# First attention: raw scores taken ahead of the image tokens' softmax steps, and a third buffer for them

## Chip, cores and metric

The kernel runs on one core of one Trainium2 chip. The metric is device time in microseconds (us). The engines are called TensorE (PE in the profile), VectorE (DVE), ScalarE (ACT), GpSimd (POOL) and SyncE (SP).

## What is computed

Two layers act on an input x of 4 batch elements, 512 rows and 160 columns, with a context of 77 tokens of width 256 for each element. The change lies in the first attention of the first layer, which has 20 heads of 8 columns. Of the 77 tokens 73 are text and the last 4 (NIP) are image tokens:

```python
q = heads(x @ W_q)
probs_t = softmax(q @ k_text * scale)            # 73 text tokens
text_out = probs_t @ v_text
attn_scores = q @ k_ip * scale                   # 4 image tokens: the raw scores
qsem = l2norm(probs_t @ text_ehs)
sem = qsem @ l2norm(ip_ehs)
fused = attn_scores + 0.5 * sem
probs_ip = softmax(fused) * spatial_mask
out = (text_out + probs_ip @ v_ip) @ W_out + b_out + x
```

The second layer follows: self-attention with 20 heads of 64, cross-attention to the context, and a gated feed-forward part. It is most of the kernel's time and the change doesn't touch it.

## The kernel before

Every engine has its instructions in an order written out by hand; engines wait for one another by semaphores (`need_at(signal, n)`), and each engine's queue is in order. There is no planner.

The first attention makes four passes b = 0 to 3, one for each batch element, of 20 slots u = 0 to 19, one for each head (`first_slot`, one function for each engine). In slot u TensorE forms head u's product of the exponentials with a Gram matrix (`gram_rows`, L1534), and VectorE multiplies that with the exponentials (`weighted_gram`, L1023). Other work is spread over the slots by the `if` lines. Pass b finishes element b - 1 and prepares element c = b + 1 meanwhile: `past` says that there is an element before, `after` that there is one to come. Pass 0 has only the second kind, pass 3 only the first, passes 1 and 2 have both.

Three pieces of that other work meet around slot 11:

- Natural scores of element c. TensorE computes the scores with query rows on the partitions for one 128-row tile i at a time (`natural_scores`, L1571), in slots 11, 14, 15 and 16, into PSUM banks 0 to 3. VectorE's `take_natural(c, i)` takes the row maximum over the text tokens (L1110) and copies the raw scores of the image tokens out (L1111) into `ip_s[c]`, which frees the banks.
- The image tokens' softmax of element b - 1. VectorE's `ip_scores(b - 1, k)` has five steps on a 128x320 tile: k = 0 (L1064) and k = 1 (L1069) form the semantic part, k = 2 (L1072) adds the raw scores from `ip_s[b - 1]`, k = 3 (L1074) takes the maximum and k = 4 (L1076) subtracts it. Each waits for the one before. ScalarE's exponential (`ip_exps`, slot 13) and VectorE's `ip_probs` (slots 14 and 15) follow.
- Transposed scores of element b. In slot 12 TensorE, behind `gram_rows` and `turn_heads` (L1584), runs `scores0(b, 4)` (L1518, L1520), the last lane group, into the same banks 0 to 3. It waits until `take_natural(c, 0)` has emptied them:

```python
if j == NG - 1 and element(b + 1):
    need_at(nat0_taken, RT * (b + 1) + 1)
```

In slot 13 VectorE takes the extra rows (`take_extra`, L1032 to L1038), which TensorE needs in slot 14 ahead of `ip_values` and the next natural scores. GpSimd meanwhile inverts norms (L587), spreads the Gram matrix (L572, L575) and splits later weights into leading parts and rests (`split_job`, L543 to L554).

`ip_s` has two buffers in the `ksum` room for elements 0 to 2, so element 2 shares one with element 0, and a room in `w0_room` for element 3.

Of the kernel before, what the change touches and what calls it, by code (L numbers as in the profile page):

```python
# [14 lines left out]
ALU = mybir.AluOpType  # L15
# [4 lines left out]
BANK = 512  # L20
B, S, C = 4, 512, 160
E = 256
NT = 77
NIP = 4
NTX = NT - NIP
H = 20
# [6 lines left out]
RT = S // P  # L33
# [8 lines left out]
GH = TAIL // D0  # L42
NG = H // GH
# [19 lines left out]
def build(nc, t):  # L63

    ctx = ExitStack()
    with ctx:
        def sb(name, shape, dt=F32):
            return ctx.enter_context(nc.sbuf_tensor(name, shape, dt))
# [4 lines left out]
        def sig(name):  # L73
            return Signal(sem(name))
# [58 lines left out]
        vals = sb("vals", [P, RT, INNER])  # L133
# [42 lines left out]
        ring = [prob[:, 0, :], prob[:, 1, :], probT[:, :, :].rearrange("p c q -> p (c q)")]  # L176
        room = ksum[:, :, :].rearrange("p h q -> p (h q)")
        flat_w0 = w0_room[:, :, :, :].rearrange("p s k n -> p (s k n)")
        ip_s = [room[:, 320 * (i % 2):320 * (i % 2) + 320].rearrange("p (h k) -> p h k", k=NIP) for i in range(B - 1)]
        ip_s.append(flat_w0[:, 0:320].rearrange("p (h k) -> p h k", k=NIP))  # L180
        ip_p = [room[:, 640:960].rearrange("p (h k) -> p h k", k=NIP)] * (B - 1)
        ip_p.append(flat_w0[:, 320:640].rearrange("p (h k) -> p h k", k=NIP))
        flatT = probT[:, :, :].rearrange("p c q -> p (c q)")
# [30 lines left out]
        def qrep(b, j):  # L214
            return slots[NG * (b % 2) + j]
# [77 lines left out]
        ip_step = sig("ip_step")  # L293
# [77 lines left out]
        def element(b):  # L371
            return 0 <= b < B
# [541 lines left out]
        def _(v):  # L914
# [20 lines left out]
            def need_at(s, n):  # L935
                v.wait_ge(s.handle, n)
# [119 lines left out]
            def ip_scores(b, k):  # L1056
                per_head = [P, RT * H, NIP]
                p = ip_p[b]
                if k == 0:
                    need_at(q_rn_ready, b + 1 if b < B - 1 else B - 1 + RT)  # L1060
                    need_at(ip_rn_ready, 1)
                    if 0 < b < B - 1:
                        need_at(a0n_ready, b)
                    nc.vector.tensor_tensor(p, sx[:, b % 2, :, 1:], q_rn[:, :].unsqueeze(2).broadcast_to(per_head),  # L1064
                                            ALU.mult).then_inc(ip_step.up(), 1)
                    return
                need_at(ip_step, 4 * b + k)
                if k == 1:
                    nc.vector.scalar_tensor_tensor(p, p, SEM_SCALE, ip_rn[:, b:b + 1, :].broadcast_to(per_head),  # L1069
                                                   ALU.mult, ALU.mult).then_inc(ip_step.up(), 1)  # L1070
                if k == 2:
                    nc.vector.tensor_tensor(p, p, ip_s[b], ALU.add).then_inc(ip_step.up(), 1)  # L1072
                if k == 3:
                    nc.vector.tensor_reduce(mx4[:, :], p, X, ALU.max).then_inc(ip_step.up(), 1)  # L1074
                if k == 4:
                    nc.vector.tensor_tensor(p, p, mx4[:, :].unsqueeze(2).broadcast_to(per_head),  # L1076
                                            ALU.subtract).then_inc(ip_ready.up(), 1)
# [22 lines left out]
            def take_natural(b, i):  # L1100
                need_at(nat0_mm, RT * b + i + 1)
                if b and i == 0:
                    need_at(m0_tr, b)
                if b == B - 1 and i == 0:
                    need_at(prep_mm, B)
                if 2 <= b < B - 1 and i == 0:
                    need_at(ip_step, 4 * (b - 2) + 3)
                s0 = scores[:, 0:4, 0:NG * KT].rearrange("p r (j k) -> p r j k", j=NG)
                to = nmx[:, i, :].rearrange("p (r x) -> p r x", r=GH)[:, :, 0:NG]
                nc.vector.tensor_reduce(to, s0[:, :, :, 0:NTX], X, ALU.max, negate=True).then_inc(dve.up(), 1)  # L1110
                nc.vector.tensor_copy(ip_s[b].rearrange("p (i r j) n -> p i r j n", i=RT, r=GH)[:, i, :, :, :],  # L1111
                                      s0[:, :, :, NTX:NT]).then_inc(nat0_taken.up(), 1)

            def lane_rest(out, one, leading, need, n, mask, done):
# [46 lines left out]
            def first_slot(b, u):  # L1161
                after, past = element(b + 1), element(b - 1)
                c = b + 1
                weighted_gram(b, u)
                if past and u == 0:
                    take_extra(b - 1, 3, bank[7])
                if after and u == 1:
                    need_at(x_hi, 2 * c + 1)
                    nc.vector.tensor_tensor(n_lo[:, c % 2, :], bank[7], n_hi[:, c % 2, :].bitcast(F32), ALU.subtract)\
                        .then_inc(x_done.up(), 1)  # L1170
                if past and u == 2:
                    take_extra(b - 1, 4, bank[7])
                if past and u == 3:
                    sem_norms(b - 1, bank[7])
                if after and u == 3:
                    need_at(x_hi, 2 * c + 2)
                    nc.vector.tensor_tensor(n_tail[P // 2:, c % 2, :], bank[6][P // 2:, :],
                                            n_tail[P // 2:, c % 2, :].bitcast(F32), ALU.subtract).then_inc(x_done.up(), 1)
                if u in (4, 8, 13):
                    take_extra(b, (4, 8, 13).index(u), bank[7])  # L1180
                if after and u in (5, 6, 7, 9, 10):
                    j = (5, 6, 7, 9, 10).index(u)
                    lane_rest(qrep(c, j), bank[7], qrep(c, j), q0_hi, NG * c + j + 1, 0, q0_ready)
                if after and u == 8:
                    vip_columns(c)
                if past and u == 10:
                    ip_scores(b - 1, 0)
                if past and u == 11:
                    ip_scores(b - 1, 1)
                    ip_scores(b - 1, 2)  # L1190
                if after and u == 11:
                    take_natural(c, 0)
                if past and u == 12:
                    ip_scores(b - 1, 3)
                if past and u == 13:
                    ip_scores(b - 1, 4)
                if after and u == 14:
                    take_natural(c, 1)
                if past and u in (14, 15):
                    ip_probs(b - 1, 2 * (u - 14))  # L1200
                    ip_probs(b - 1, 2 * (u - 14) + 1)
                if after and u in (15, 16):
                    take_natural(c, u - 13)
                if past and u in (18, 19):
                    add_first(b - 1, u - 18, bank[7])

                if b == B - 2 and u == 17:
                    v.wait_ge(rest_in, 16 * len(rest_loads))
                    for z in (gain, shift):
                        for r in range(1, REP):  # L1210
                            last = nc.vector.tensor_copy(z[r * TAIL:(r + 1) * TAIL, 1:, 1], z[0:TAIL, 1:, 1])
                    last.then_inc(scales_spread, 1)
                    v.wait_ge(scales_spread, 1)
                    statistics(0, 0)
                    statistics(0, 1)
                if b == B - 2 and u == 18:
                    statistics(0, 2)
                    statistics(0, 3)
                if b == B - 1:
                    if u == 0:  # L1220
                        norm_rows(0, 0)
                        norm_rows(0, 1)
                    if u in (1, 5, 6, 7):
                        i = (1, 5, 6, 7).index(u)
                        norm_columns(0, i, bank[7])
                        if i < 2:
                            norm_rows(0, i + 2)
                    if u == 9:
                        query_rest(0)
                    if u == 11:  # L1230
                        add_bias(0)
                    if u == 14:
                        query_rest(1)
                        need_at(s0_mm, 2 * NG * B)
                        nc.vector.memset(mrow[:, :].bitcast(F32), 0.0)
                        nc.vector.memset(ones_r[:, :].bitcast(F32), 1.0).then_inc(ones_ready, 1)
                        v.wait_ge(ones_ready, 1)
                    if u == 15:
                        key_rest(0)
                    if u == 17:  # L1240
                        key_rest(1)
                    if u >= 16:
                        row_max(0, u - 16)
# [126 lines left out]
            for g in range(G + 4):  # L1370
                b, p = divmod(g, PAIRS)
# [101 lines left out]
            for n in range(1, B * FT):  # L1473
                b, f = divmod(n, FT)
# [779 lines left out]
```

## Time and profile before

| | |
|---|---|
| Median of 3 runs | 1252.99 us (1250.91 to 1253.5) |
| Profiled execution | 1252.52 us, span 1250.8 us |
| Mean granted TensorE clock | 0.973 of full speed |
| TensorE matmul busy | 1160.8 us, 93% of the span |
| VectorE busy | 793.7 us, 63% |
| ScalarE busy | 496.1 us, 40% |
| GpSimd busy | 495.9 us, 40% |
| Chain that ended last | TensorE 80%, VectorE 11%, issue 5%, ScalarE 3% |

The span runs from the first to the last instruction of the profiled execution; its own time holds what lies around it. The chain that ended last is followed back from the last instruction, at each step to what released it, and its shares say how much of the span each engine held up. Busy shares are means over stages of different kinds, so the rows below are read stretch by stretch.

### The profile page before, as it was taken

Reading aid. Unit: us, or ns where it says so; the run is one execution under the profiler, and the core shown is the slowest. Engines: PE = TensorE matmul, PEld = TensorE weight load, DVE = VectorE, ACT = ScalarE, POOL = GpSimd, SP = SyncE. Lnnn points to the kernel's source line nnn. Section 1 sums busy time; section 2 is a strip of 40 time slices with the busy share of each in tenths; the row PEclk is TensorE's granted clock in tenths of the full one; section 3 lists DMA queues with packets and bytes.
Section 4 is the critical chain, followed back from the end, with each engine's and each line's share of the span. In section 5 each row is a group of like instructions: output and inputs, shape, how many; then the busy total and the mean of one; then the engine's idle time right before and its main releaser. Section 6 shows DMA issues by size and latency. Waiting matters only on the chain.

```text
span 1250.8 us, 19053 instructions
## 1 busy us (share of the span) xinstructions
PE 1160.8 (93%) x7508; PEld 729.3 (58%) x7508; DVE 793.7 (63%) x1543; ACT 496.1 (40%) x723; POOL 495.9 (40%) x288
## 2 busy tenths in 40 slices
PE   6789888889999999999999999999988999998898
PEld 5334443355556665556655566555565676776677
DVE  5454657676776566655667555675218877878584
ACT  2446454444444333443344432344224435343211
POOL 5425362408744444443445546444403333122000
PEclk9699898899999999999999999999998999999899
DMA  6010101000000000000000000002000000000001
GB/s 136 1 44 1 43 1 53 1 1 1 1 2 1 1 1 1 1 21 2 1 1 1 22 1 1 1 1 85 1 24 12 12 12 1 1 1 1 1 11 32
DMA packets 17718, 16.68 MB, mean 13 GB/s; under 512 B 4427, under 2 KB 15071, under 8 KB 17631
## 3 DMA queue, kind: packets, MB, share of 16 engines
q1 hardware_dynamic: 15200, 13.84, 4.1%
q10 hardware_dynamic: 2431, 1.63, 0.5%
q8 instruction: 61, 1.00, 0.3%
q14 instruction: 26, 0.21, 0.1%
HBM read 14.15 MB, written 1.31 MB: 12 GB/s over the span
## 4 chain that ended last, share of the span: by engine, by line
PE 80%; DVE 11%; issue 5%; ACT 3%; DMA 1%; POOL 0%; SPq 0%; POOLq 0%; DVEq 0%; ACTq 0%
PE scores L1898 10%; PE scores L1858 9%; PE scores L1492 5%; PE scores L1534 4%; PE scores L1840 4%; PE scores L2078 4%; PE scores L1931 4%; PE scores L1862 3%; PE scores L1923 3%; PE scores L1493 3%; PE scores L1494 3%; PE scores L1495 3%; PE scores L2156 3%; PE scores L2144 3%; PE scores L1909 3%
## 5 line engine op out<-in xcount | busy, mean ns | idle before, releaser
L1260 DVE TENSOR_REDUCE nmax<-scores 128x2 f32<-128x1024 f32 x160 | 195.2, 1220 | 57.0 <-PE scores L1840 56.8
L833 ACT ACTIVATE prob<-scores 128x1024 f32<-128x1024 f32 x108 | 105.7, 1026 | 169.0 <-PE scores L1862 169.0
L620 POOL TENSOR_TENSOR ksum<-prob 128x1024 f32<-128x1024 f32 x27 | 64.9, 2402 | 239.2 <-PE scores L1909 198.0
L672 ACT ACTIVATE attnT<-scores 13x512 f32<-13x512 f32 (+2 forms) x142 | 83.7, 589 | 186.1 <-PE scores L1898 91.7
L644 POOL TENSOR_TENSOR prob<-prob,inv 128x616 f32<-128x616 f32 x40 | 50.8, 1269 | 194.2 <-DVE inv L1409 194.2
L1898 PE MATMUL scores<-prob,vals 128*64 128x512 f32 x432 | 104.0, 602 | 0.0
L833 ACT ACTIVATE probT<-scores 128x1024 f32<-128x1024 f32 x52 | 51.0, 1026 | 84.5 <-PE scores L1862 84.5
L1840 PE MATMUL scores<-k_hi,q_hi 64*128 64x512 f32 x320 | 72.3, 446 | 2.2 <-DVE nmax L1260 1.2
L1858 PE MATMUL scores<-q_hi,k_hi 64*128 64x512 f32 x320 | 64.9, 399 | 7.4 <-issue 6.7
L620 POOL TENSOR_TENSOR ksum<-probT 128x1024 f32<-128x1024 f32 x13 | 31.3, 2406 | 93.9 <-PE scores L1909 93.9
L1862 PE MATMUL scores<-mrow,ones_r 64*128 64x512 f32 x320 | 65.2, 401 | 3.0 <-DVE mrow L1266 3.0
L624 POOL TENSOR_TENSOR ksum<-ksum,prob 128x1024 f32<-128x1024 f32 x27 | 64.3, 2383 | 5.0 <-ACT prob L833 3.0
L627 POOL TENSOR_TENSOR ksum<-ksum,prob 128x1024 f32<-128x1024 f32 x27 | 64.8, 2399 | 2.1
L672 ACT ACTIVATE heads_room<-scores 128x512 f32<-128x512 f32 x60 | 35.9, 598 | 75.0 <-PE scores L2156 48.9
L1858 PE MATMUL scores<-q_lo,k_hi 64*128 64x512 f32 x320 | 64.1, 393 | 0.0
L1858 PE MATMUL scores<-q_hi,k_lo 64*128 64x512 f32 x320 | 64.0, 393 | 0.0
L1023 DVE TENSOR_TENSOR probT<-scores,prob 73x512 f32<-73x512 f32 x60 | 40.9, 682 | 35.4 <-PE scores L1534 26.3
L1287 DVE TENSOR_TENSOR sums<-scores,sums 128x512 f32<-128x512 f32 x36 | 24.9, 692 | 57.2 <-PE scores L1909 57.2
L587 POOL TENSOR_TENSOR q_rn<-n2g,minus_half 128x20 f32<-128x20 f32 (+1 forms) x7 | 53.6, 7660 | 9.2 <-DVE n2g L1053 9.2
L1840 PEld LDWEIGHTS scores<-k_hi,q_hi 64*128 64x128 f32 x320 | 30.0, 184 | 46.7 <-issue 38.6
L1266 DVE CAST mrow<-scores 65x512 fp32r<-65x512 f32 x40 | 27.4, 685 | 45.8 <-PE scores L1870 45.5
L672 ACT ACTIVATE vals<-scores 128x512 f32<-128x512 f32 (+5 forms) x72 | 36.8, 511 | 41.6 <-PE scores L1814 15.2
(326 smaller groups left out, 2720.7 us busy)
## 6 DMA issues: line engine op xcount, KB each, us to landing
resid<-x ACTq DMA_DIRECT2D x4, 320.0 KB, 7.2
w2v<-L_xattn_a_wv SPq DMA_DIRECT2D x1, 1280.0 KB, 7.0
w2k<-L_xattn_a_wk SPq DMA_DIRECT2D x1, 1280.0 KB, 5.6
out<-attnT SPq DMA_DIRECT2D x4, 320.0 KB, 2.5
wo<-L_xattn_a_wo SPq DMA_DIRECT2D x1, 800.0 KB, 5.0
w2o<-L_xattn_a_wo SPq DMA_DIRECT2D x1, 800.0 KB, 7.2
w_room<-L_xattn_a_wq SPq DMA_DIRECT2D x2, 320.0 KB, 3.1
w_room<-L_xattn_a_wq SPq DMA_DIRECT2D x8, 80.0 KB, 3.0
```

The source lines that it names most:

```text
L587: nc.gpsimd.tensor_tensor(q_rn[:, lo:hi], n2g[:, lo:hi], minus_half[:, lo:hi], ALU.pow)\
L620: nc.gpsimd.tensor_tensor(total, a[:, 0:2 * BANK], a[:, 2 * BANK:4 * BANK], ALU.add)\
L624: nc.gpsimd.tensor_tensor(total, total, c[:, 0:2 * BANK], ALU.add).then_inc(ksum_step.up(), 1)
L627: nc.gpsimd.tensor_tensor(total, total, c[:, 2 * BANK:4 * BANK], ALU.add)\
L672: nc.scalar.activation(out, in_, ACT.Copy, scale=scale).then_inc(done.up(), 1)
L833: nc.scalar.activation(ring[(2 * g + c // 2) % 3][:, half:half + 2 * BANK], two, ACT.Exp)\
L1260: nc.vector.tensor_reduce(nmax[:, g % 2, i, 0:D1 + 1:D1], scores[:, 0:2, :], X, ALU.max, negate=True)\
L1492: mm(out, w[0][:, c], n_hi[:, n, :], start=True, stop=False)
L1840: last = mm(bank[h], q_hi[half, g % QK, i * P:(i + 1) * P], k_hi[half, g % QK, :], start=True, stop=True)
L1858: mm(out[h], k[half, g % QK, keys_c], q[half, g % QK, :], start=(n == 0), stop=False)
L1862: last = mm(out[h], ones_r[half, :], mrow[half, :], start=False, stop=True)
L1898: last = mm(bank[6][half, :], vals[:, c, (2 * p + h) * D1:(2 * p + h + 1) * D1], ring[(2 * g + c // 2) % 3][:, at:at + BANK], start=(c == ...
```

## The change

VectorE's order in slots 11 and 12 is altered: `take_natural(c, 0)` stands ahead of step k = 1, and step k = 2 goes from slot 11 to slot 12, behind that slot's `weighted_gram`. For this, element 2's raw scores get a buffer of their own in a free part of `vals` (two halves of 160 elements a row apart), `ip_s` is addressed in two halves everywhere, and the wait that guarded the shared buffer is removed.

```diff
@@ -176,8 +176,10 @@
         ring = [prob[:, 0, :], prob[:, 1, :], probT[:, :, :].rearrange("p c q -> p (c q)")]
         room = ksum[:, :, :].rearrange("p h q -> p (h q)")
         flat_w0 = w0_room[:, :, :, :].rearrange("p s k n -> p (s k n)")
-        ip_s = [room[:, 320 * (i % 2):320 * (i % 2) + 320].rearrange("p (h k) -> p h k", k=NIP) for i in range(B - 1)]
-        ip_s.append(flat_w0[:, 0:320].rearrange("p (h k) -> p h k", k=NIP))
+
+        ip_s = [room[:, 320 * i:320 * i + 320].rearrange("p (a x) -> p a x", a=2) for i in range(2)]
+        ip_s.append(vals[:, 2:4, 2 * BANK:2 * BANK + 160])
+        ip_s.append(flat_w0[:, 0:320].rearrange("p (a x) -> p a x", a=2))
         ip_p = [room[:, 640:960].rearrange("p (h k) -> p h k", k=NIP)] * (B - 1)
         ip_p.append(flat_w0[:, 320:640].rearrange("p (h k) -> p h k", k=NIP))
         flatT = probT[:, :, :].rearrange("p c q -> p (c q)")
@@ -1069,7 +1071,8 @@
                     nc.vector.scalar_tensor_tensor(p, p, SEM_SCALE, ip_rn[:, b:b + 1, :].broadcast_to(per_head),
                                                    ALU.mult, ALU.mult).then_inc(ip_step.up(), 1)
                 if k == 2:
-                    nc.vector.tensor_tensor(p, p, ip_s[b], ALU.add).then_inc(ip_step.up(), 1)
+                    halves_p = p.rearrange("p (a h) k -> p a (h k)", a=2)
+                    nc.vector.tensor_tensor(halves_p, halves_p, ip_s[b], ALU.add).then_inc(ip_step.up(), 1)
                 if k == 3:
                     nc.vector.tensor_reduce(mx4[:, :], p, X, ALU.max).then_inc(ip_step.up(), 1)
                 if k == 4:
@@ -1103,12 +1106,11 @@
                     need_at(m0_tr, b)
                 if b == B - 1 and i == 0:
                     need_at(prep_mm, B)
-                if 2 <= b < B - 1 and i == 0:
-                    need_at(ip_step, 4 * (b - 2) + 3)
                 s0 = scores[:, 0:4, 0:NG * KT].rearrange("p r (j k) -> p r j k", j=NG)
                 to = nmx[:, i, :].rearrange("p (r x) -> p r x", r=GH)[:, :, 0:NG]
                 nc.vector.tensor_reduce(to, s0[:, :, :, 0:NTX], X, ALU.max, negate=True).then_inc(dve.up(), 1)
-                nc.vector.tensor_copy(ip_s[b].rearrange("p (i r j) n -> p i r j n", i=RT, r=GH)[:, i, :, :, :],
+                tile = ip_s[b][:, i // 2, i % 2 * H * NIP:(i % 2 + 1) * H * NIP]
+                nc.vector.tensor_copy(tile.rearrange("p (r j n) -> p r j n", r=GH, j=NG),
                                       s0[:, :, :, NTX:NT]).then_inc(nat0_taken.up(), 1)
 
             def lane_rest(out, one, leading, need, n, mask, done):
@@ -1185,12 +1187,12 @@
                     vip_columns(c)
                 if past and u == 10:
                     ip_scores(b - 1, 0)
+                if after and u == 11:
+                    take_natural(c, 0)
                 if past and u == 11:
                     ip_scores(b - 1, 1)
+                if past and u == 12:
                     ip_scores(b - 1, 2)
-                if after and u == 11:
-                    take_natural(c, 0)
-                if past and u == 12:
                     ip_scores(b - 1, 3)
                 if past and u == 13:
                     ip_scores(b - 1, 4)
```

## Rows read from the trace of the kernel before

**Rows 1.** TensorE's timeline in pass 1: start, duration, engine, line, operation; idle before.

```profile
128.97 0.40 PE L1571 MATMUL scores<-krep,q_lo 32*128 32x78 f32 x8
...
130.26 0.60 PE L1584 MATMUL scores<-ident,attnT 128*128 128x128 f32 x4
133.53 0.80 PE L1518 MATMUL scores<-k_lo,krep 32*128 32x512 f32 x4 [2.66 <-DVE ksum L1111]
```

**Rows 2.** TensorE's timeline in pass 2.

```profile
187.83 0.60 PE L1584 MATMUL scores<-ident,a0n_odd 128*128 128x128 f32 x4
190.88 0.77 PE L1518 MATMUL scores<-q_lo,krep 32*128 32x512 f32 x4 [2.45 <-DVE w_room L1111]
```

**Rows 3.** VectorE's timeline in pass 1.

```profile
128.73 0.68 DVE L1023 TENSOR_TENSOR probT<-scores,prob 73x512 f32<-73x512 f32 x1
129.33 0.47 DVE L1069 SCALAR_TENSOR_TENSOR ksum<-ksum,ip_rn 128x320 f32<-128x320 f32 x1
129.84 1.59 DVE L1072 TENSOR_TENSOR ksum<-ksum 128x320 f32<-128x320 f32 x1
131.56 1.68 DVE L1110 TENSOR_REDUCE attnT<-scores 128x20 f32<-128x1460 f32 x1
133.15 0.23 DVE L1111 COPY ksum<-scores 128x80 f32<-128x80 f32 x1
...
133.90 0.47 DVE L1074 TENSOR_REDUCE mx<-ksum 128x80 f32<-128x320 f32 x1
...
141.90 1.68 DVE L1110 TENSOR_REDUCE attnT<-scores 128x20 f32<-128x1460 f32 x1 [0.54 <-PE scores L1571]
```

**Rows 4.** VectorE's timeline in passes 2 and 3.

```profile
186.31 0.68 DVE L1023 TENSOR_TENSOR probT<-scores,prob 73x512 f32<-73x512 f32 x1
...
188.93 1.67 DVE L1110 TENSOR_REDUCE attnT<-scores 128x20 f32<-128x1460 f32 x1
...
198.02 1.68 DVE L1110 TENSOR_REDUCE attnT<-scores 128x20 f32<-128x1460 f32 x1 [0.58 <-PE scores L1571]
...
250.03 0.69 DVE L1023 TENSOR_TENSOR probT<-scores,prob 73x512 f32<-73x512 f32 x1 [1.13 <-PE scores L1534]
```

**Rows 5.** TensorE's timeline in pass 0.

```profile
78.86 0.50 PE L1518 MATMUL scores<-q_lo,krep 32*128 32x512 f32 x4 [0.97 <-DVE ksum L1111]
```

**Rows 6.** VectorE's timeline in pass 0.

```profile
82.28 0.26 DVE L1032 RECIPROCAL inv<-scores 128x16 f32<-128x16 f32 x1 [0.90 <-PE scores L1555]
...
82.57 0.29 DVE L1038 TENSOR_TENSOR attnT<-scores,inv 128x128 f32<-128x128 f32 x1
...
84.44 1.68 DVE L1110 TENSOR_REDUCE attnT<-scores 128x20 f32<-128x1460 f32 x1 [0.61 <-PE scores L1571]
```

**Rows 7.** Stretches: length, busy time of each engine, then PEclk (granted clock), DMA share, GB/s.

```profile
88.50:89.00 0.50, 0.00 (x0) 0.00 (x0) 0.50 (x3) 0.41 (x1) 0.00 (x0) 0.56 0.00 0
132.50:133.00 0.50, 0.00 (x0) 0.00 (x0) 0.50 (x1) 0.00 (x0) 0.50 (x1) 0.93 0.00 0
...
140.00:152.00 12.00, 9.55 (x91) 4.74 (x89) 10.16 (x17) 4.62 (x9) 0.00 (x0) 1.00 0.07 20
...
190.50:191.00 0.50, 0.12 (x4) 0.15 (x5) 0.50 (x3) 0.00 (x0) 0.42 (x2) 0.96 0.00 0
204.50:205.00 0.50, 0.50 (x9) 0.45 (x6) 0.26 (x1) 0.00 (x0) 0.00 (x0) 0.61 0.00 0
```

**Rows 8.** GpSimd's timeline in passes 0 and 1.

```profile
76.88 1.41 POOL L572 COPY attnT<-gram 73x1460 f32<-73x1460 f32 x1 [14.05 <-ACT gram L672]
...
129.27 1.82 POOL L572 COPY vals<-gram 73x1460 f32<-73x1460 f32 x1 [0.81 <-ACT gram L672]
...
133.08 1.55 POOL L550 TENSOR_TENSOR wq_lo<-w2o,wq_hi 128x640 fp32r<-128x640 f32 x1
```

**Rows 9.** Two source lines: operation, count, durations in ns (min/median/max), starts.

```profile
L1069 DVE SCALAR_TENSOR_TENSOR w_room<-w_room,ip_rn x1: 2529/2529/2529, 356.7 to 356.7; 128x320 f32<-128x320 f32 x1
...
L1072 DVE TENSOR_TENSOR ksum<-ksum x3: 493/1586/1586, 129.8 to 246.0; 128x320 f32<-128x320 f32 x3
```

## The prediction

> **What bounds the kernel now.** I read the chain of waits first, then TensorE's own timeline around the two places the diff touches, then VectorE's and GpSimd's timelines beside it, and last the clock in half-microsecond stretches. From this point of the kernel on the order is serial: pass b of the first attention hands to pass b+1, and pass 3 to the second attention, and TensorE is the engine the chain returns to. So a microsecond of TensorE's idle time here reaches the end, unless something else is then late.
>
> In pass 1, slot 12, TensorE has its head turns done at 130.26 + 0.60 = 130.86 and starts `scores0` only at 133.53, after 2.66 us of idle put down to VectorE's copy at L1111 [rows 1]. Pass 2 repeats it: done at 188.43, start at 190.88, 2.45 us idle [rows 2]. VectorE's rows say why. The natural scores were in PSUM at 128.97 + 0.40 = 129.37 [rows 1], and VectorE was free of slot 11's weighted Gram product at 128.73 + 0.68 = 129.41, but it then did the image-token steps k = 1 (0.47) and k = 2 (1.59) and began the maximum at 131.56 [rows 3]. Pass 0, which has no earlier element and so no image-token steps, is the control: there the same place costs 0.97 us of idle [rows 5].
>
> The second view is the clock. In pass 1 the granted clock falls to half (1.2 GHz) at about 133.0, while TensorE still stands, and in pass 2 at about 191.0 [rows 7]. The work behind the stall then runs slow: `scores0`'s first four matmuls take 0.80 and 0.77 us against 0.50 in pass 0 [rows 1, 2, 5].
>
> **The wait that goes.** After the change the maximum stands directly behind the Gram product. Its start is the later of the two times above: about 129.42 in pass 1, and 186.31 + 0.68 = 186.99 in pass 2 [rows 4]. From its start to `scores0` it took 133.53 - 131.56 = 1.97 and 190.88 - 188.93 = 1.95 us [rows 1 to 4], which the change leaves alone. So `scores0` starts at 131.39 and 188.94: 2.14 + 1.94 = 4.08 us earlier. What is late next is still VectorE's copy, but by little: TensorE is ready at 130.86 and 188.43, so some 0.5 us of idle stay. The removed semaphore wait was behind its own producer on the same queue, so it costs and gives nothing; the third buffer only makes the new order legal (a 160-element half read at a stride, 320 elements as before). Passes 0 and 3 have no swap. In pass 3 step k = 2 goes behind the next Gram product, where VectorE waits 1.13 us for TensorE one slot later [rows 4], against a step of 0.49 [rows 9]: nothing, and 0.5 us without that cover.
>
> **The clock that comes back.** I price it by the same code at different clocks, from `scores0` to the maximum of slot 14: 84.44 - 78.86 = 5.58 us in pass 0 [rows 5, 6], 141.90 - 133.53 = 8.37 in pass 1 [rows 1, 3], 198.02 - 190.88 = 7.14 in pass 2 [rows 2, 4]. The excess is 2.79 + 1.56 = 4.35 us. With 0.5 us of idle, less than pass 0's 0.97 at full speed, I take it all back.
>
> It isn't free of a return. Waits of the same passes further on (slots 15 and 16, the maxima of the other row tiles behind the softmax's last steps) stay as they are. Pass 0 loses the clock there at 88.5 and pass 2 at 204.6; pass 1 alone keeps it, over 140 to 152, having been slow just before [rows 7]. I let pass 1 now lose it there too, at the price of the shorter fall, 1.56 us; the bounds are 0 and 2.79.
>
> **The steps that move.** Steps k = 1 (pass 1 and 2, now behind the maximum) and k = 2, k = 3 (now in slot 12) land later, in a stretch where GpSimd is splitting weights. A step with both inputs in SBUF pays for that: k = 2 takes 0.49 in the pass where GpSimd is idle and 1.59 in the two where it runs [rows 9], ending about 0.34 us after GpSimd's copy ends (129.27 + 1.82 = 131.09) [rows 3, 8]. So one meeting costs 1.10 us. Step k = 1 got there first and took 0.47; the copy then took 1.82 instead of pass 0's 1.41, so without it GpSimd's queue runs about 0.4 us earlier [rows 8].
>
> The Trainium skill has this as a rule: SBUF — State Buffer, section "Who interferes with whom", says a VectorE instruction with two SBUF inputs and a GpSimd instruction that reads SBUF exclude each other, and whoever comes second waits for the whole of the other. It speaks against the change, since each moved step becomes the second one. By the rule alone all three would wait in both passes, and the sum would be 2.3 us worse (1249.9) than with the value that the rows give below.
>
> How much reaches TensorE: in pass 1 the copy ends near 129.42 + (133.15 - 131.56) + 0.23 = 131.24. Behind it come k = 1, Gram product 12, k = 2, k = 3, Gram product 13, alone 0.47 + 0.68 + 0.49 + 0.47 + 0.68 = 2.79 us [rows 3, 9], to 134.03; the extra rows that follow are due at 131.39 + (82.28 - 78.86) = 134.81 [rows 5, 6]. That is 0.78 us of slack. Next, between the end of the extra rows (82.57 + 0.29 = 82.86) and the maximum of slot 14 (84.44) lie 1.58 us for k = 4 and a Gram product, 1.17 alone: 0.41 slack [rows 6]. The low end is 0 (every step gets in first, as k = 1 does in the trace). The high end is two meetings before the extra rows and one after: (2.20 - 0.78) + (1.10 - 0.41) = 2.1 us per pass. Against the queue moved up, k = 1 meets a short cast, k = 2 the subtraction at L550 (1.55 us [rows 8]) and k = 4 a later one of that kind, so I take 0.95, nearest the middle, twice: 1.9. Queued behind k = 4 is ScalarE's exponential and behind that its slot-14 copies, which TensorE needs only a slot later.
>
> **The sum.** -4.08 - 4.35 + 1.56 + 1.9 = -4.97 us, against the profiled execution's 1252.52 us (span 1250.8, the rest before and after it): 1247.55, so 1247.6. The profiled execution lies 0.47 us below the median of 1252.99. The faster and slower bounds below are 2.5 us either side of that median, 0.2%, about what this kernel's runs can tell from no change (they spread over 2.6 us).
>
> **The rivals.**
>
> Clean gain: no step meets GpSimd and no new fall comes. -4.08 - 4.35 = -8.4, so 1244.1. For it: k = 1's record. Against: pass 0's and pass 2's later falls [rows 7].
>
> The clock does not come back: the falls only move, to the waits of slots 13 to 16, and last as long. Then -4.08 + 1.9 = -2.2, so 1250.3. For it: pass 0 has no long stall in slot 12 and still falls at 88.5 [rows 7]; the 0.95 us per pass would be new idle time. Against: pass 2 falls at both places, so the two falls add up. TensorE: Matmul & The Clock Gate, Part 1, of the Trainium skill says the monitor runs free of the kernel's start, so that the moment of a change varies between runs; by that the falls of this one trace need not repeat, and the time would lie near this rival's in some runs and near the clean one's in others.
>
> No change: something other than VectorE holds `scores0`. It would be 1252.5. The idle time is put down to L1111 in both passes [rows 1, 2], so little speaks for it.
>
> Slower: the moved steps take GpSimd's turn so badly that slot 14 starts later than now. Place: k = 1, k = 2 and k = 4 in passes 1 and 2. Price: the worst meeting in the trace made a k = 1 step last 2.53 instead of 0.47, 2.06 us more [rows 9]. Three of those per pass less 1.19 slack are 5.0, twice 10.0; with the idle time back the clock stays as it is, and -4.08 + 10.0 = +5.9 gives 1258.4. It decides above 2.04 + 1.19 = 3.2 us of waiting per pass. Against: that meeting was with a longer GpSimd instruction of another stage, and the split's last 1.55 us.
>
> **How the numbers follow.** Forecast 0.58, clean 0.15, clock not back 0.20, no change 0.03, slower 0.04. The forecast and the clean case are faster by over 2.5 us, but for some 0.02 of the forecast's upper edge; of the third case, 2.2 us off the profile and 2.7 off the median, about a quarter. That gives 0.76 faster, 0.20 same, 0.04 slower. The range is 1243.8 to 1250.8: it takes in the clean case and most of the third, and leaves about 0.13 out.
>
> **What would show it.** Right: TensorE's idle before `scores0` in passes 1 and 2 near 0.5 us, its first matmuls at 0.50 us and the clock full through slots 12 and 13; step k = 2 behind the Gram product with a duration near 1.6; slot 14's maximum about 0.95 us later behind `scores0` than pass 0's 5.58; a fall in pass 1 near slot 16. Wrong: idle there still above 2 us, half clock in slots 12 and 13 as before, slot 14 more than 2 us late behind GpSimd, or a gain that some later wait (pass 3's query splits, the weights' transfers) takes back.

## The result and the profile after

| | before | after |
|---|---|---|
| Median of 6 runs each | 1252.36 us (1250.91 to 1253.5) | 1242.48 us (1240.38 to 1246.43) |
| Ratio of after to before, 95% interval | | 0.9926 [0.9911, 0.9942] |
| Profiled execution | 1252.52 us, span 1250.8 | 1246.15 us, span 1244.4 |
| Mean granted TensorE clock | 0.973 | 0.977 |

The kernel is 9.3 us faster by the ratio. The profiled execution is only 6.4 us faster than the one of before. That gap is a result too: executions of the changed kernel spread over 6 us, and a further seven (experiment 1) had a median of 1245.4.

TensorE's timeline of the changed kernel in slot 12 of pass 1, with the head turns in front of the wait, and of pass 2:

```profile
130.44 0.60 PE L1586 MATMUL scores<-ident,attnT 128*128 128x128 f32 x4
131.58 0.50 PE L1520 MATMUL scores<-k_lo,krep 32*128 32x512 f32 x4 [0.53 <-DVE vals L1113]
```

```profile
185.83 0.50 PE L1520 MATMUL scores<-q_lo,krep 32*128 32x512 f32 x4 [0.53 <-DVE w_room L1113]
```

Both waits fall to 0.53 us (2.66 and 2.45 before [rows 1, 2]), and the first four matmuls of `scores0` take 0.50 us in both, as in pass 0 [rows 5]. VectorE's timeline, pass 1 and then pass 2, shows the new order (line numbers are up to three higher than before):

```profile
128.93 0.68 DVE L1025 TENSOR_TENSOR probT<-scores,prob 73x512 f32<-73x512 f32 x1
129.60 1.68 DVE L1111 TENSOR_REDUCE attnT<-scores 128x20 f32<-128x1460 f32 x1
...
131.35 0.97 DVE L1071 SCALAR_TENSOR_TENSOR ksum<-ksum,ip_rn 128x320 f32<-128x320 f32 x1
...
132.84 0.47 DVE L1075 TENSOR_TENSOR ksum<-ksum 128x320 f32<-128x320 f32 x1
...
135.49 0.81 DVE L1079 TENSOR_TENSOR ksum<-ksum,mx 128x320 f32<-128x320 f32 x1
...
137.15 1.68 DVE L1111 TENSOR_REDUCE attnT<-scores 128x20 f32<-128x1460 f32 x1 [0.25 <-PE scores L1573]
```

```profile
183.85 1.68 DVE L1111 TENSOR_REDUCE attnT<-scores 128x20 f32<-128x1460 f32 x1
...
191.40 1.68 DVE L1111 TENSOR_REDUCE attnT<-scores 128x20 f32<-128x1460 f32 x1 [0.24 <-PE scores L1573]
```

The maximum (L1111) starts when the Gram product in front of it ends. From `scores0` to the maximum of slot 14 it is 137.15 - 131.58 = 5.57 us in pass 1 and 191.40 - 185.83 = 5.57 in pass 2, where it was 8.37 and 7.14 [rows 1 to 4]. That is pass 0's 5.58, to 0.01 us: in this order the steps that moved cost the path nothing. GpSimd's timeline beside it:

```profile
129.45 1.41 POOL L574 COPY vals<-gram 73x1460 f32<-73x1460 f32 x1 [0.79 <-ACT gram L674]
...
131.26 0.72 POOL L545 CAST wq_hi<-w2o 128x640 fp32r<-128x640 f32 x1
131.92 0.98 POOL L546 CAST wq_tail<-w2o 128x640 fp32r<-128x640 f32 x1
132.98 1.76 POOL L552 TENSOR_TENSOR wq_lo<-w2o,wq_hi 128x640 fp32r<-128x640 f32 x1
134.70 1.25 POOL L553 TENSOR_TENSOR wq_tail<-wq_tail,minus_hi 128x640 fp32r<-128x640 f32 x1
```

Its copy is back at 1.41 us, as in pass 0 [rows 8], since step k = 1 no longer gets in first. Step k = 1 (L1071) now lasts 0.97 instead of 0.47 [rows 3]: it ends 0.34 us after the cast's end at 131.98. Step k = 2 (L1075) lasts 0.47: it begins at 132.84, as the second cast (L546) ends, and gets in ahead of the subtraction (L552, 132.98). Step k = 4 (L1079) lasts 0.81, 0.33 more than before, and ends 0.35 us after the multiplication (L553) that it met. Not one of them pays 1.10 us.

Stretches of the changed kernel, with the granted clock as the third number from the right:

```profile
131.00:143.00 12.00, 9.07 (x77) 4.30 (x76) 11.08 (x22) 6.97 (x12) 6.48 (x6) 1.00 0.27 82
143.50:144.00 0.50, 0.50 (x13) 0.45 (x10) 0.23 (x2) 0.00 (x0) 0.00 (x0) 0.71 0.00 0
198.00:198.50 0.50, 0.50 (x5) 0.28 (x2) 0.39 (x1) 0.00 (x0) 0.00 (x0) 0.82 1.07 293
225.50:226.00 0.50, 0.37 (x2) 0.29 (x2) 0.47 (x2) 0.00 (x0) 0.50 (x1) 0.63 0.00 0
273.00:273.50 0.50, 0.50 (x8) 0.44 (x6) 0.50 (x1) 0.00 (x0) 0.00 (x0) 0.92 0.00 0
```

The clock is full from 131 to 143, and falls at 143.7, 198.3, 225.6 and 273.4. The slot-14 maximum of pass 1 comes at 137.15 instead of 141.90 (4.75 us earlier), that of pass 2 at 191.40 instead of 198.02 (6.62 earlier) [rows 3, 4]. The second attention's first cast of maxima comes 8.03 us earlier, but its second one only 6.51, behind the fall at 273.4; from there to the end the two traces keep that distance to 0.2 us.

### The profile page after: what moved, and what is told of

The parts are those of the page before. It is cut to its first block, busy times and chain, and to the rows that moved or that the text cites. A ratio compares the mean times of both kernels' runs of the same rounds, so it can differ in the third digit from the quotient of the medians.

```text
span 1244.4 us, 19053 instructions
## 1 busy us (share of the span) xinstructions
PE 1158.9 (93%) x7508; PEld 729.6 (59%) x7508; DVE 792.9 (64%) x1543; ACT 497.1 (40%) x723; POOL 496.2 (40%) x288
## 4 chain that ended last, share of the span: by engine, by line
PE 80%; DVE 11%; issue 5%; ACT 3%; DMA 0%; POOL 0%; SPq 0%; POOLq 0%; DVEq 0%; ACTq 0%
PE scores L1900 10%; PE scores L1860 9%; PE scores L1494 5%; PE scores L1536 4%; PE scores L1842 4%; PE scores L2080 4%; PE scores L1933 4%; PE scores L1864 3%; PE scores L1925 3%; PE scores L1495 3%; PE scores L1496 3%; PE scores L1497 3%; PE scores L2158 3%; PE scores L2146 3%; PE scores L1911 3%
```

## The experiments

Each was timed against the kernel before on its own chip (1251.8 us median in the runs of experiments 1 to 4, 1252.1 in those of 5 to 8).

**1. The changed kernel again.** No edit.

> The changed kernel unaltered, for a second trace and for the spread of its times. Theory 1 (wait plus clock): the gain is 4.1 us of wait and 4.4 us of clock in passes 1 and 2, everywhere, and what differs between executions is where TensorE's clock falls further on; slots 12 to 14 of passes 1 and 2 repeat to 0.1 us (idle before scores0 0.53, scores0 to the maximum of slot 14 5.58), and a faster execution shows fewer or shorter falls behind slot 15. Rival (wait alone): the clock's falls cost nothing that lasts, and a faster execution differs by waits, at the same number of falls.

Measured: 1245.4 us median of 7 (1241.26 to 1246.3), ratio 0.9947 [0.9928, 0.9967]. This trace's span is 1239.7, 4.7 us below the other trace of the same code. Its clock, stretch by stretch:

```profile
139.00:139.50 0.50, 0.50 (x1) 0.29 (x2) 0.50 (x2) 0.00 (x0) 0.00 (x0) 0.54 0.65 200
145.00:268.00 123.00, 107.28 (x626) 54.23 (x624) 87.85 (x195) 64.27 (x96) 44.77 (x17) 1.00 0.05 14
...
268.50:269.00 0.50, 0.50 (x7) 0.41 (x6) 0.11 (x1) 0.23 (x1) 0.00 (x0) 0.75 0.00 0
```

From 145 to 268 the clock never leaves full speed, where the first trace fell twice, near slot 16 of pass 2 (198.3) and in pass 3 (225.6). What the change itself touches repeats: idle before `scores0` 0.54, to the slot-14 maximum 136.23 - 130.66 = 5.57. Of the 4.7 us, 131.58 - 130.66 = 0.92 lie ahead of it already; the rest lies behind it. Passes 2 and 3, counted from the first weighted Gram product of one pass to that of the next (pass 3 to its last), are 1.1 and 1.5 us shorter without their falls. In pass 1 the clock falls in both, at 143.7 and at 139.0, and yet from this pass's `scores0` to that of pass 2 it is 54.25 us in the first trace and 52.80 in the second (52.67 in experiment 4, without a fall there): the one fall costs 1.6 us, the other 0.1. Theory 1 holds for what differs, falls that come in one execution and not in another; what one of them costs also depends on where it comes. The Trainium skill's statement, that the clock monitor runs free of the kernel's start (TensorE: Matmul & The Clock Gate, Part 1), agrees with these two traces of one program.

**2. The wait kept, the clock kept up.** Against the kernel before; the results of the extra matmuls aren't read.

```diff
+                if past and after and u == 12:
+                    for _ in range(11):
+                        mm(bank[7], w0q[0][:, 0:P], n_hi[:, c % 2, :], start=True, stop=True)
                 if past and u in (12, 16):
                     turn_heads(b - 1, (12, 16).index(u), bank[7])
```

> The kernel before, with eleven extra 128x512 matmuls (2.6 us, result unused) on TensorE in slot 12 of passes 1 and 2, in the time in which it stands. The wait stays whole, the clock should stay full. Theory 1: scores0 starts as late as before (within 0.2 us), its first matmuls take 0.50 us, scores0 to the slot-14 maximum is 5.6 us in both passes, and 3 to 4.4 us are gained (some given back by a fall near slot 16 of pass 1): about 1248.5. Rival (wait alone): no change, 1252.4.

Measured: 1248.19 us (1243.64 to 1251.4), ratio 0.9974 [0.9959, 0.9989]. TensorE's timeline in pass 1 and VectorE's maxima:

```profile
129.95 3.13 PE L1767 MATMUL scores<-n_hi,w0q_hi 128*128 128x512 f32 x11
...
133.65 0.51 PE L1518 MATMUL scores<-k_lo,krep 32*128 32x512 f32 x4
```

```profile
131.68 1.68 DVE L1110 TENSOR_REDUCE attnT<-scores 128x20 f32<-128x1460 f32 x1
...
139.23 1.68 DVE L1110 TENSOR_REDUCE attnT<-scores 128x20 f32<-128x1460 f32 x1 [0.58 <-PE scores L1571]
```

`scores0` starts at 133.65, still released by the late maximum (131.68), yet its matmuls take 0.51 us and the slot-14 maximum follows after 139.23 - 133.65 = 5.58 us instead of 8.37 (in pass 2 also 5.58, instead of 7.14). Extra work that nobody reads makes the kernel 3.3 us faster by the ratio. The rival is out: the clock is a gain of its own, and the stall costs more than its length.

**3. Only step k = 2 moved.** Against the changed kernel:

```diff
-                if after and u == 11:
-                    take_natural(c, 0)
                 if past and u == 11:
                     ip_scores(b - 1, 1)
+                if after and u == 11:
+                    take_natural(c, 0)
```

> The changed kernel with step k = 1 put back ahead of the first natural scores; only step k = 2 goes behind the Gram product. Theory 1: the scores are taken 0.4 to 0.5 us later than in the changed kernel, idle before scores0 is 1.0 us in passes 1 and 2, as in pass 0, the clock stays full there, and the time is 0.8 to 1.0 us above the changed kernel's. Rival (wait alone): the same 0.8 to 1.0 us. A rival on the clock: 1.0 us of idle already loses it, and the time is 3 to 5 us above the changed kernel's.

Measured: 1244.8 us (1243.59 to 1249.63), ratio 0.9953 [0.9938, 0.9967]: not told apart from the changed kernel. TensorE's `scores0` in both passes, and VectorE in pass 1:

```profile
130.16 0.51 PE L1520 MATMUL scores<-k_lo,krep 32*128 32x512 f32 x4 [0.85 <-DVE vals L1113]
...
183.32 0.50 PE L1520 MATMUL scores<-q_lo,krep 32*128 32x512 f32 x4 [0.81 <-DVE w_room L1113]
```

```profile
134.08 1.36 DVE L1079 TENSOR_TENSOR ksum<-ksum,mx 128x320 f32<-128x320 f32 x1
...
135.96 1.66 DVE L1111 TENSOR_REDUCE attnT<-scores 128x20 f32<-128x1460 f32 x1
```

Idle before `scores0` is 0.85 and 0.81 us, 0.3 more than in the changed kernel (1.0 was expected), and the clock stays full there. The order has a second price here: GpSimd's copy lasts 1.84 us again, behind k = 1, and its first cast 1.64, behind k = 2, so k = 4 comes second to more of the multiplication and lasts 1.36 us instead of 0.81. That outlasts its slack: the slot-14 maximum follows `scores0` after 135.96 - 130.16 = 5.80 us, and 5.81 in pass 2, instead of 5.57. By the trace, putting k = 1 behind as well is thus worth some 0.5 us a pass, 1.1 in all, which the medians can't tell. Nearly the whole gain is k = 2, the step that had met GpSimd's copy; the rival on the clock fell.

**4. Extra matmuls in slots 15 and 16 of the changed kernel.** Their results aren't read.

```diff
+                if after and u in (15, 16):
+                    n = H * b + u
+                    need_at(gp_ready, n)
+                    need_at(ext_evac, n)
+                    for _ in range(4):
+                        mm(bank[4 + (n + 1) % 2], w0q[0][:, 0:P], n_hi[:, c % 2, :], start=True, stop=True)
                 if after and u in (11, 14, 15, 16):
                     natural_scores(c, (11, 14, 15, 16).index(u))
```

> The changed kernel, with four extra 128x512 matmuls (0.93 us, result unused) in slots 15 and 16 of passes 0 to 2, where TensorE stands 0.9 to 1.1 us for VectorE's copy. Theory 1: the falls near slot 16 go in all three passes (2.8, 1.5 and 1.6 us by the trace of the changed kernel and of before) and the time is 3 to 6 us below the changed kernel's. Rival (wait alone): no change, or up to 1 us slower where the extra matmuls outlast the wait.

Measured: 1238.08 us (1237.16 to 1239.53), ratio 0.9895 [0.9874, 0.9917], 7.3 us below experiment 1. Stretches of passes 0 to 2:

```profile
78.00:92.00 14.00, 13.25 (x113) 6.82 (x114) 10.28 (x17) 6.06 (x10) 6.14 (x7) 1.00 0.16 49
132.00:148.00 16.00, 15.56 (x125) 9.02 (x124) 12.28 (x20) 7.21 (x13) 2.34 (x2) 1.00 0.14 43
187.00:203.00 16.00, 15.41 (x109) 7.77 (x107) 13.72 (x35) 6.63 (x11) 1.12 (x2) 1.00 0.38 104
...
219.00:226.00 7.00, 6.34 (x25) 2.19 (x26) 3.43 (x10) 1.61 (x2) 4.80 (x1) 0.54 0.00 0
```

No fall is left in slots 12 to 18 of the three passes; the one of pass 3 (219 to 226) stays. The waits that the matmuls fill are no shorter: in pass 1 the natural scores of slot 15 start 7.65 us behind `scores0`, 7.54 in the first trace of the changed kernel. The four runs spread over 2.4 us where experiment 1's seven spread over 5.

**5. The buffer without the order.** The changed kernel with VectorE's order of before:

```diff
-                if after and u == 11:
-                    take_natural(c, 0)
                 if past and u == 11:
                     ip_scores(b - 1, 1)
+                    ip_scores(b - 1, 2)
+                if after and u == 11:
+                    take_natural(c, 0)
                 if past and u == 12:
-                    ip_scores(b - 1, 2)
                     ip_scores(b - 1, 3)
```

> The third buffer, the two-halves addressing and the dropped semaphore wait, with VectorE's order of before. Both theories: no change, within 2.5 us of the kernel before, and idle before scores0 of 2.66 and 2.45 us as before. A rival on the buffer: the strided third buffer or the dropped wait moves step k = 2 or the copy by more than 0.1 us.

Measured: 1251.28 us (1244.22 to 1253.0), ratio 0.9991 [0.9975, 1.0006]. Its `scores0` in passes 1 and 2:

```profile
133.15 0.80 PE L1520 MATMUL scores<-k_lo,krep 32*128 32x512 f32 x4 [2.46 <-DVE vals L1113]
```

```profile
191.02 0.80 PE L1520 MATMUL scores<-q_lo,krep 32*128 32x512 f32 x4 [2.47 <-DVE w_room L1113]
```

No change in the time, but pass 1's idle time is 2.46 and not 2.66 us: the maximum now starts at 131.19, as k = 2 ends, where it stood 0.13 us behind before [rows 3]. The dropped semaphore wait, which stood only in that pass, had cost 0.2 us, so the rival on the buffer has that much right. The time doesn't show it; the change's order makes it moot. The price of the stall isn't fixed either: in pass 1 the slot-14 maximum follows `scores0` after 140.19 - 133.15 = 7.04 us here, not 8.37, and the clock falls again at 143.

**6. The wait alone, at full clock.** The kernel before with the extra matmuls of experiments 2 and 4.

> The kernel before with both sets of extra matmuls (slot 12 of passes 1 and 2, slots 15 and 16 of passes 0 to 2), so that TensorE's clock stays full through all of it while the wait stays. Against the changed kernel with the extra matmuls of slots 15 and 16 (1238.1) it measures the wait alone. Theory 1: 4.1 us above that, 1242 us, and 9 to 10 us below the kernel before. Rival (wait alone): the wait is worth the whole 6.5 to 7 us, so 1244.6 to 1245, and the matmuls are worth nothing by themselves.

Measured: 1242.82 us (1241.61 to 1243.55), ratio 0.9931 [0.9916, 0.9947]. Against experiment 4 that is 4.7 us for the wait, or 4.5 by the ratios; the prediction had 4.08. In the two traces, from first weighted Gram product to first, pass 1 differs by 54.97 - 52.83 = 2.14 us and pass 2 by 56.17 - 54.21 = 1.96, 4.10 together. Theory 1 again. The clock is full throughout:

```profile
126.00:148.00 22.00, 21.23 (x173) 12.20 (x173) 17.45 (x29) 9.44 (x17) 7.96 (x7) 1.00 0.20 61
180.00:206.00 26.00, 25.19 (x193) 14.59 (x191) 21.94 (x48) 12.08 (x20) 8.65 (x9) 1.00 0.24 64
```

**7. Lateness put in by hand.** Experiment 4's kernel with three more reductions:

```diff
                     ip_scores(b - 1, 2)
                     ip_scores(b - 1, 3)
+                    if after:
+                        for _ in range(3):
+                            nc.vector.tensor_reduce(sum4[:, :], ip_p[b - 1], X, ALU.add).then_inc(dve.up(), 1)
+                            own()
```

> The changed kernel with the extra matmuls of slots 15 and 16 and, behind step k = 3 in slot 12 of passes 1 and 2, three more VectorE reductions (0.5 us each, result unused): 1.5 us of lateness put where the prediction feared GpSimd's. Theory (slack): VectorE had 0.56 us free before the extra rows and 0.25 us before slot 14's maximum; 1.5 us outlast them, step k = 4 then meets a later GpSimd instruction, and slot 14's maximum comes 0.8 to 1.6 us later behind scores0 (6.4 to 7.2 us instead of 5.57); the time is 1.6 to 3.2 us above 1238.1. Rival (no bearing): VectorE's lateness there does not reach TensorE at all, 5.6 us and no change.

Measured: 1242.45 us (1240.5 to 1244.39), ratio 0.9931 [0.9915, 0.9946], 4.4 us above experiment 4. VectorE and TensorE in pass 1:

```profile
129.21 1.52 DVE L1199 TENSOR_REDUCE sum<-ksum 128x80 f32<-128x320 f32 x3
...
131.85 1.51 DVE L1079 TENSOR_TENSOR ksum<-ksum,mx 128x320 f32<-128x320 f32 x1
...
133.88 1.66 DVE L1111 TENSOR_REDUCE attnT<-scores 128x20 f32<-128x1460 f32 x1
```

```profile
127.03 0.51 PE L1524 MATMUL scores<-k_lo,krep 32*128 32x512 f32 x4 [0.53 <-DVE vals L1113]
...
131.99 0.84 PE L1644 MATMUL scores<-w0out,vipT 128*112 128x160 f32 x3 [0.72 <-DVE a0n_odd L1040]
```

The maximum of slot 14 comes 133.88 - 127.03 = 6.85 us behind `scores0`, 1.28 more than without (6.87 in pass 2). TensorE waits 0.72 us for the extra rows, and k = 4 meets a later GpSimd instruction and lasts 1.51 instead of 0.81. So lateness does reach TensorE once it outlasts some half a microsecond. Twice 1.28 is 2.6 us, inside the 1.6 to 3.2 expected; the 4.4 of the medians isn't. Where the other 1.8 us come from is not shown: the two traces' spans differ by 2.3 us only, and this one has a fall at 268.6 that experiment 4's hasn't, but a shorter one in pass 3.

**8. Extra matmuls everywhere.** Experiment 4's kernel with six extra matmuls ahead of each of the opening's natural scores, some behind, and five in slots 2, 6 and 7 of pass 3.

> The changed kernel with extra matmuls (results unused) wherever TensorE stands for 0.7 to 1.9 us in the first attention: the opening's waits for the natural scores, slots 15 and 16 of passes 0 to 2, and slots 2, 6 and 7 of pass 3. Theory 1: the opening's 20 us at half clock and pass 3's fall go as well; 12 us of matmuls at half clock give 6 us, pass 3 gives 2 to 3, so 1229 to 1232. If a fall comes in the opening all the same, its extra matmuls outlast the waits and 3 to 6 us of that are lost. Rival (wait alone): no faster than 1238.

Measured: 1237.28 us (1235.74 to 1238.38), ratio 0.9888 [0.987, 0.9905], the best of all, but 0.8 us below experiment 4 and not 6 to 9. Pass 3's fall goes. In the opening the clock falls at 29.2, ahead of the first extra matmuls, and those then take 2.93 us at half clock and outlast the wait that they fill:

```profile
29.35 1.64 PE L1640 MATMUL scores<-w0out,vipT 128*112 128x160 f32 x4 [0.83 <-DVE vipT L1132]
30.93 2.93 PE L1693 MATMUL scores<-n_hi,w0q_hi 128*128 128x512 f32 x6
33.79 0.86 PE L1573 MATMUL scores<-krep,q_hi 32*128 32x78 f32 x12
```

The clock comes back earlier, at about 43 us instead of 51.5, but pass 1's first weighted Gram product starts at 96.16 us in this trace and at 96.12 in experiment 4's, so the opening gains nothing this way. Pass 3 is 2.6 us shorter in the trace, of which the medians show 0.8: by the times alone the rival, no faster than 1238, isn't excluded.

## Why the prediction was wrong

**The wait that goes: right.** `scores0` was put at 0.5 us of idle and 4.08 us earlier in sum; the trace has 0.53 twice, and experiment 6 against 4 gives 4.10 us by the traces and 4.5 to 4.7 by the times, within what the runs can tell. That the dropped semaphore wait gives nothing missed 0.2 us in pass 1 (experiment 5), inside the same term.

**The clock that comes back: right.** Both passes return to 5.57 us, so the 4.35 us of the trace before came back in full, and experiment 2 shows them without the change. **The fall put into pass 1 near slot 16 came** in both traces; its price of 1.56 held in the first (1.6) and not in the second (0.1).

**The steps that move: wrong, and this is the step that failed.** The prediction charged 1.9 us for k = 1, k = 2 and k = 4 meeting GpSimd. Measured: 0.0. Two things were mis-sized. A meeting cost about what was left of GpSimd's instruction when VectorE's step began, less some 0.13 us: 0.50 of the 0.63 left of the cast, nothing for k = 2, 0.33 of the 0.46 left of the multiplication. The prediction's bound priced each at the 1.10 of the one long copy that the trace before happened to show. And each lay inside its own slack, 0.50 of 0.78 and 0.33 of 0.41, so that nothing was handed on. (Both slacks were larger still: 0.56 and 0.25 us are left free behind the meetings. Consecutive records of VectorE overlap by some 0.08 us, as 131.20 + 0.23 and 131.35 do, which a sum of durations counts twice.) The bound "0" was the right end. The prediction named the short cast for k = 1, but then took a value near the middle of its bounds instead of pricing each meeting in the new order to the end. The Trainium skill's rule (SBUF — State Buffer, "Who interferes with whom") held as stated, since k = 1 waited out a cast and k = 4 a multiplication, each ending about 0.34 us behind it. The price lay in how much of each instruction was left. That the term is nothing holds for this order only: in experiment 3 k = 4 lasted 1.36 us and handed on 0.23 per pass, and in experiment 7 1.5 us of lateness cost 1.3 per pass.

Without that term the sum is -6.9 us and 1245.7, and the profiled execution is 1246.15. So close a match is in part luck: the first trace also has a shorter fall in pass 3 (1.4 us gained, 8.03 against 6.62) and a new one at 273.4 (1.5 us lost), neither of which was in the sum.

**The range: one trace's falls stood for all.** The forecast of 1247.6 lies 5.1 us above the median; the term above is 1.9 of that, and the other 3.2 are here. The sum took pass 2's and pass 3's falls as fixed, at one price. Over executions they are not: the first six runs have a median 3.7 us below the profiled one, the thirteen of both sets 1243.87, and the second trace shows what a faster execution has, two falls fewer and a cheap one. The clean rival's time (1244.1) was nearest, though with a fall in pass 1 that it did not have; the rival whose clock does not come back is out, as is the slower one. Which falls each of the other executions had is not known, as only two have a trace, so for the median this stays argued.

## What to carry to other kernels

A stall of TensorE that takes its clock is worth its own length and then the slow work behind it: here, in one trace, 4.1 us of waiting hid another 4.4, and extra matmuls that keep the clock up show by themselves how much. When a step is moved to where it meets another engine's instructions, walk it through that engine's queue instruction by instruction and take off the slack, as the price of one old meeting is not the price of the next. Where falls of the clock differ between executions, one trace gives the mechanism but not the median, and a fall can cost 1.6 us or 0.1.

## What the runs showed of the hardware

Matmuls whose result nobody reads, 4 of them in each of two waits per pass, took some 6 to 7 us off the kernel (1238.08 against experiment 1's 1245.4, and against 1243.87 over all thirteen), by the clock, as the waits stayed. One microsecond of idle in a slot did not take the clock (0.97 in pass 0, 0.85 in experiment 3), while several such waits in slots 14 to 16 did in most passes, though not in pass 2 of experiment 1, which has the same waits (0.98 and 1.09) at full clock. Step k = 2 got in between two GpSimd instructions that followed each other within 0.1 us, and GpSimd paid: its subtraction lasted 1.76 us instead of 1.55.
